# Separate SBUF buffers for the decays of GpSimd's scan steps

## Chip, cores and metric

The kernel runs on one NeuronCore of a Trainium2 chip. The metric is device time in microseconds from one launch to its end, the median of several runs on the chip. The engines are TensorE (PE; its weight loads are shown as PEld), VectorE (DVE), ScalarE (ACT), GpSimd (POOL) and SyncE (SP), which issues transfers.

## The reference

Two layers over x of 4 sequences x 256 tokens x 256 features in float32: attention, a mixture of 32 experts with 4 chosen, a bidirectional state space layer, and a feed-forward layer whose weights come from a table of 16 values. The change is in the third, in the selective scan: a decay dA, a recurrence over the tokens, and a sum over 16 states, for 512 channels, once forward and once from the last token to the first. Cut to what matters:

```python
def _selective_scan(xi, dt, Bm, Cm, A, D):
    def step(h, inp):
        dt_t, B_t, C_t, x_t = inp
        dA = jnp.exp(dt_t[..., None] * A)
        h = dA * h + (dt_t * x_t)[..., None] * B_t[:, None, :]
        y = jnp.einsum('bds,bs->bd', h, C_t)
        return (h, y)
    ...
    return jnp.swapaxes(ys, 0, 1) + xi * D
...
fwd = _mamba(h, ...)
bwd = _mamba(jnp.flip(h, 1), ...)
r = fwd + jnp.flip(bwd, 1) + h
```

## The kernel before

The program runs the layers one after the other; the state space layer is the function mamba. Its scan is cut into 256 steps (STEPS). A step is one state of one block of 128 channels over 512 tokens, which are two sequences: a tile of 128 partitions x 512 elements, tokens along the free axis. 64 steps make a segment (4 channel blocks x 16 states): segments 0 and 1 are the two halves of the tokens forward, 2 and 3 backward. 32 steps make a pair (PSTEP): two channel blocks b = 0 and 1 in turn, n % 2, over the 16 states.

Step n passes through the engines like this.
- SyncE loads the rows of B and C for a state, spread over all partitions, into rings of 3 and 5 buffers (rows_B, rows_C).
- GpSimd multiplies u by the row of B for two steps at once (L2080, tile uB, 128x1024, ring of 3, UPAIRS).
- ScalarE makes the decay, exp(dt * A) (L2182, tile da, 128x510), and, where it is needed, writes zeros into the first token of both sequences (L2181, 128x2), so that the scan starts anew there. da is a ring of three PSUM banks (DABUF), taken by step number n % 3.
- VectorE scans: h = da * h + uB along the tokens. For a step whose product GpSimd makes, the result goes to SBUF (L2295, tile hS, ring of 4); otherwise in place, into the da bank (L2298).
- The product with the row of C: VectorE makes hV from the da bank one step later (L2197, ring of 4), or GpSimd makes hP from hS (L2090, ring of 3).
- TensorE adds hV or hP up in two PSUM banks ya (L2323).

on_pool(n) says which product GpSimd makes: within 32 steps, those with n % 32 % 7 of 1, 3 or 5, except in the last four (LATE): 12 of 32, 96 in all. GpSimd's order is uB of a pair of steps r, then hP of those of the steps 2r - 4 and 2r - 3 that are its own. pool_steps(n) and vector_steps(n) count the steps of either kind before n.

All orders are written out by hand, with semaphores. ScalarE may write the da bank of step n when step n - 3 has let it go: a GpSimd step with its scan (s_sc), a VectorE step only with its product (s_hv). The zero column is left out where the bank last held a GpSimd step of the same direction (stays), as that scan did not overwrite it. GpSimd's uB waits for the scan two steps short of three pairs back (s_sc), its hP for the scan of its step.

Beside the steps, each engine has a program of side work (the projections of the next segment, the gates, the outputs), each piece due at a step number, the numbers after yield. VectorE's is side_vector; input_vector there makes u out of a PSUM bank (L1990), and ScalarE's keep_dt waits for it. c.over(name, shape, under) places a tile over the memory of another one that is no longer in use.

Of the kernel before, what the change touches and what calls it, by code (L numbers as in the profile page):

```python
# [24 lines left out]
P = 128  # L25
D = 256
KC = D // P
NSEQ, SEQ = 4, 256
# [1243 lines left out]
STEPS = NSEG * SSTEP  # L1272
LASTPAIR = STEPS // PSTEP - 1
BROWS, CROWS = 3, 5
UPAIRS, CBUF, PBUF, DABUF, HBUF = 3, 4, 3, 3, 4
LATE = 4

AHEAD = 2
# [29 lines left out]
def on_pool(n):  # L1308

    return n % PSTEP % 7 in (1, 3, 5) and n % PSTEP < PSTEP - LATE  # L1310
# [7 lines left out]

def vector_steps(n):
    return n - pool_steps(n)  # L1320


def place(n):
# [44 lines left out]
def mamba(c, g, dram, wt, ws, acc, hh, hl, xn, sc, first_weights):  # L1368
# [30 lines left out]
    with ExitStack() as ctx:  # L1399
# [591 lines left out]

        def side_vector(e, seg):
            k = seg + 1
            yield 17 if seg else 10
            input_vector(e, seg, 2)
            if k == NSEG:
                yield 24
                out_vector(e, seg - 1, 0)
            yield 28
            input_vector(e, seg, 3)  # L2000
            if seg == 0:
                yield 51
                split_vector(e, 0)
                yield 55
                split_vector(e, 1)
                yield 58
                input_vector(e, k, 0)
                yield 59
                input_vector(e, k, 1)
                split_vector(e, 2)  # L2010
                yield 62
                split_vector(e, 3)
                return
            if k < NSEG:
                yield 33
                out_vector(e, seg - 1, 0)
            yield 42
            out_vector(e, seg - 1, 1)
            if k < NSEG:
                yield 58  # L2020
                input_vector(e, k, 0)
                yield 59
                input_vector(e, k, 1)


# [1 line left out]
        with nc.Block() as block:  # L2027
# [65 lines left out]
            @block.scalar  # L2093
            def _(e):
                def root(h):
                    b = slice(h * HB, (h + 1) * HB)
                    e.wait_ge(s_va, h + 1)
                    e.activation(sm[:, 1, b], sm[:, 0, b], ACT.Sqrt).then_inc(s_sd, 1)

                def features(h):  # L2100
                    for k in range(KC):
                        e.wait_ge(s_tp, KC * h + k + 1)
                        e.activation(g.feat[:, k, half_of(h)], TB[h][k][:, :], ACT.Copy).then_inc(s_ft, 1)

                def gelu(h, m):
                    hs = half_of(h)
                    e.wait_ge(s_in, KC * h + m + 1)
                    e.activation(acc[:, m, hs], INB[h][m][:, :], ACT.Gelu, bias=wt.b_in[:, m:m + 1]).then_inc(s_h, 1)
                    e.wait_ge(s_h, KC * h + m + 1)
                    e.activation(hh[:, m, hs], acc[:, m, hs], ACT.Copy).then_inc(s_hh, 1)  # L2110

                root(0)
                e.preload_act_table_set("gelu_and_others")
                features(0)
                gelu(0, 0)
                gelu(0, 1)
                e.preload_act_table_set("sqrt_and_others")
                root(1)
                e.preload_act_table_set("gelu_and_others")
                e.wait_ge(s_pad, 3)  # L2120
                e.wait_ge(ws[0].ready, ws[0].count)

                def take(m):
                    e.wait_ge(s_x, m + 1)
                    if m >= 2:
                        e.wait_ge(s_cs, (DCONV - 1) * (m - 1))
                    e.activation(raw[:, m % 2, :, PADC:PADC + SEQ], by_seq(XB[m % 2][:, :]), ACT.Copy).then_inc(s_raw, 1)
                    e.activation(xi[:, 0, m, :], XB[m % 2][:, :], ACT.Identity, bias=ws[0].cvb[:, m:m + 1],
                                 scale=ws[0].cvw[:, m, PADC:DCONV]).then_inc(s_tap, 1)

                def silu(m):
                    e.wait_ge(s_cs, (DCONV - 1) * (m + 1))
                    e.activation(xi[:, 0, m, :], xi[:, 0, m, :], ACT.Silu).then_inc(s_xi, 1)

                def silu_gate(m):
                    e.wait_ge(s_z, m + 1)
                    e.activation(sz[:, 0, m, :], GZ[0][m][:, :], ACT.Silu).then_inc(s_zc, 1)

                take(0)
                take(1)  # L2140
                features(1)
                gelu(1, 0)
                take(2)
                gelu(1, 1)
                take(3)
                e.preload_act_table_set("silu_and_others")
                silu(0)
                silu(1)
                silu(2)
                silu(3)  # L2150
                silu_gate(0)
                silu_gate(1)
                e.preload_act_table_set("natural_log_exp_and_others")
                for i, w in enumerate(ws):
                    e.wait_ge(w.ready, w.count)
                    e.activation(w.A[:, :, :], w.A[:, :, :], ACT.Exp).then_inc(s_A, 1)
                    e.wait_ge(s_A, 2 * i + 1)
                    e.activation(w.A[:, :, :], w.A[:, :, :], ACT.Copy, scale=-1.0).then_inc(s_A, 1)
                first_dt_scalar(e)
                side = None  # L2160
                for n in range(STEPS):
                    seg, pair, d, b, r = place(n)
                    if n % SSTEP == 0:
                        if side:
                            side.finish()
                        side = Side(side_scalar(e, seg))
                        e.wait_ge(s_A, 4)
                    if n % PSTEP < 2:
                        e.wait_ge(s_dtc, DB * seg + d + 1)
                    if n >= DABUF:  # L2170
                        if on_pool(n - DABUF):
                            e.wait_ge(s_sc, n - DABUF + 1)
                        else:
                            e.wait_ge(s_hv, vector_steps(n - DABUF + 1))
                    to, first = by_seq(da[n % DABUF][:, :]), 0 if seg < 2 else SEQ - 1
                    rest = slice(1, SEQ) if seg < 2 else slice(0, SEQ - 1)


                    stays = n >= DABUF and on_pool(n - DABUF) and place(n - DABUF)[0] // 2 == seg // 2
                    if not stays:  # L2180
                        e.activation(to[:, :, first], sc.zero[:, :], ACT.Copy).then_inc(s_da, 1)  # L2181
                    e.activation(to[:, :, rest], by_seq(dt[:, d, :])[:, :, rest], ACT.Exp,  # L2182
                                 scale=ws[seg // 2].A[:, d, r % DS:r % DS + 1]).then_inc(s_da, 2 if stays else 1)
                    if n == 0:
                        keep_dt(e, 0, 1)
                    side.advance(n % SSTEP)
                side.finish()

            @block.vector
            def _(e):  # L2190
                def product(n):
                    k, r = vector_steps(n), place(n)[4]
                    e.wait_ge(s_rc[r % CROWS], 16 * (r // CROWS + 1))
                    if k >= CBUF:
                        e.wait_ge(s_av, k - CBUF + 1)
                    e.wait_ge(s_sc, n + 1)
                    e.tensor_tensor(hV[:, k % CBUF, :], da[n % DABUF][:, :], RC[:, r % CROWS, :],  # L2197
                                    ALU.mult).then_inc(s_hv, 1)

                def gate(pair, b):  # L2200
# [77 lines left out]
                for n in range(STEPS):  # L2278
# [8 lines left out]
                    e.wait_ge(s_da, 2 * n + 2)  # L2287
                    e.wait_ge(s_ub, r + 1) if n else e.wait_ge(s_uf, 1)
                    way = slice(None) if seg < 2 else slice(None, None, -1)
                    a = da[n % DABUF]  # L2290
                    if on_pool(n):
                        k = pool_steps(n)
                        if k >= HBUF:
                            e.wait_ge(s_hp, k - HBUF + 1)
                        e.tensor_tensor_scan(hS[:, k % HBUF, way], a[:, way], uB[:, r % UPAIRS, b, way], 0.0,  # L2295
                                             ALU.mult, ALU.add).then_inc(s_sc, 1)
                    else:
                        e.tensor_tensor_scan(a[:, way], a[:, way], uB[:, r % UPAIRS, b, way], 0.0,  # L2298
                                             ALU.mult, ALU.add).then_inc(s_sc, 1)
                    if n and not on_pool(n - 1):  # L2300
# [381 lines left out]
def build(nc, dram, out):  # L2682
    with ExitStack() as ctx:
# [68 lines left out]
        with ExitStack() as mm:  # L2752
# [8 lines left out]
            def in_place(name, shape, dt=F32):  # L2761
# [20 lines left out]
            sc.parts = [g.rows0,  # L2782
                        nc.alloc_sbuf_tensor_at("rows_sum1", parts, F32, offset=c.at[sc.hV.name])]
            sc.zero = c.sb(mm, "zero", [P, NHS])
            sc.dtr, sc.e1 = c.over("dtr", [P, HALF], g.feat), c.over("e1", [P, 2, HALF], g.feat, skip=8 * HALF)
            sc.bcr = c.over("bcr", [2 * DS, HALF], g.feat, skip=12 * HALF)

# [3 lines left out]
                out_weights(nc.sync, dram, "fm", sc)  # L2791

            hh, hl = (c.sb(mm, n, [P, KC, T], F32R) for n in ("hh", "hl"))
            xn = c.over("ln3_xn", [P, NB, D], sc.u)
            mamba(c, g, dram, wt, [wf, wb], acc, hh, hl, xn, sc, first_weights)
        finish(c, g, out, wt, acc, lh, ll)
# [69 lines left out]
```

## Time and profile before

| | us |
|---|---|
| median of 3 runs | 926.2 |
| lowest and highest run | 926.14, 929.97 |
| profiled execution, its own time | 933.29 |
| profiled execution, span from first to last instruction | 931.6 |

The profile is of one execution. Its span is the time from the first to the last instruction of the program; the execution's own time has the little around that. Busy times are the time in which an engine has an instruction running; idle time is put down to the group of instructions that ran after it, with what ended it. A scan stage of some 437 us lies between 417 and 854 us of the span.

### The profile page before, as it was taken

To read this page: it belongs to the slowest core of one execution; us is meant where nothing else is said; L and a number is where in the kernel's file an instruction comes from. 1 tells how busy PE (TensorE), PEld (TensorE's weight loads), DVE (VectorE), ACT (ScalarE), POOL (GpSimd) and SP (SyncE) were. 2 spreads that over 40 slices of the span, in tenths; PEclk is the share of its full clock that TensorE was granted. 3 is DMA by queue.
4 is the path that set the end of the run, shared out by engine and by line. 5 is a ranking of instruction groups with operands and counts; after the bars stand their busy time and mean duration, and the time that the engine had idled before them with its cause. 6 is when DMAs were issued, how large, how long until landed. Compare 5 with 4: busy or idle time off the path is not lost. (4 is left out here: it accounts for less than half of the span.)

```text
span 931.6 us, 13473 instructions
## 1 busy us (share of the span) xinstructions
PE 763.1 (82%) x3802; PEld 498.8 (54%) x3802; DVE 762.8 (82%) x1261; ACT 541.9 (58%) x1299; POOL 655.5 (70%) x454
## 2 busy tenths in 40 slices
PE   4889886899999994787868788786988757777998
PEld 2566654466666661435544455455645544422786
DVE  3588867578899895749989899998999989999743
ACT  1588854444444441676688776676875776552332
POOL 3178852477777771239989989999998999995000
PEclk9899999899999996998988699889998988899999
DMA  4000008698889836116557656566556656552001
GB/s 116 1 1 1 0 18 315 258 414 300 311 292 344 310 100 208 47 48 172 155 148 200 165 128 161 181 142 164 142 166 171 158 154 155 171 155 66 1 1 46
DMA packets 67347, 141.77 MB, mean 152 GB/s; under 512 B 12688, under 2 KB 23312, under 8 KB 65104
## 3 DMA queue, kind: packets, MB, share of 16 engines
q1 hardware_dynamic: 56432, 117.62, 42.2%
q0 software_dynamic: 6048, 18.59, 5.6%
q10 hardware_dynamic: 4800, 4.78, 1.5%
q8 instruction: 28, 0.46, 0.2%
q14 instruction: 39, 0.32, 0.1%
HBM read 129.92 MB, written 11.04 MB: 151 GB/s over the span
## 5 line engine op out<-in xcount | busy, mean ns | idle before, releaser
L2080 POOL TENSOR_TENSOR uB<-u,rows_B 128x1024 f32<-128x1024 f32 x127 | 298.1, 2356 | 0.1
L2298 DVE TENSOR_TENSOR_SCAN da<-da,uB 128x512 f32<-128x512 f32 x160 | 193.0, 1220 | 20.9 <-ACT da L2182 18.8
L2323 PE MATMUL ya<-ident,hV 128*128 128x128 f32 x560 | 98.6, 307 | 48.6 <-DVE hV L2197 48.6
L2090 POOL TENSOR_TENSOR hP<-hS,rows_C 128x512 f32<-128x512 f32 x96 | 121.8, 1269 | 19.0 <-DVE hS L2295 12.5
L2323 PEld LDWEIGHTS ya<-ident,hV 128*128 128x128 f32 x560 | 73.8, 157 | 100.5 <-DVE hV L2197 71.8
L2295 DVE TENSOR_TENSOR_SCAN hS<-da,uB 128x512 f32<-128x512 f32 x96 | 115.5, 1203 | 7.6 <-issue 3.9
L2197 DVE TENSOR_TENSOR hV<-da,rows_C 128x512 f32<-128x512 f32 x160 | 106.6, 667 | 0.9 <-DMA rows_C<-bc_rows 0.9
L1232 PE MATMUL gups<-wring,xT 128*128 128x448 f32 x252 | 105.6, 542 | 0.0
L2181 ACT ACTIVATE da<-zero 128x2 f32<-128x2 f32 x160 | 27.7, 173 | 128.2 <-DVE hV L2197 127.6
L1140 POOL DMA_INDIRECT xg<-x_rows,li x63 | 71.7, 1138 | 39.0 <-issue 16.7
L1147 POOL DMA_INDIRECT y_rows<-y,yi x63 | 69.8, 1109 | 22.4 <-issue 17.1
L2182 ACT ACTIVATE da<-dt,fm_A 128x510 f32<-128x510 f32 x128 | 85.0, 674 | 0.0
L2182 ACT ACTIVATE da<-dt,bm_A 128x510 f32<-128x510 f32 x128 | 84.5, 674 | 0.0
L1069 DVE SCALAR_TENSOR_TENSOR lutw<-eq,lutb,lutw 128x865 f32<-128x865 bf16 x75 | 83.5, 1113 | 0.0
L372 POOL TENSOR_TENSOR prob<-prob,ri 128x1024 f32<-128x1024 f32 x32 | 60.6, 1893 | 22.9 <-DVE ri L535 22.9
L606 ACT ACTIVATE prob<-sps,mx 128x256 f32<-128x256 f32 x128 | 58.9, 478 | 7.3 <-DVE mx L531 7.2
L1232 PEld LDWEIGHTS gups<-wring,xT 128*128 128x128 f32 x252 | 47.8, 191 | 27.3 <-issue 23.8
L2323 PEld LDWEIGHTS ya<-ident,hP 128*128 128x128 f32 x336 | 44.6, 151 | 22.7 <-issue 20.2
L2323 PE MATMUL ya<-ident,hP 128*128 128x128 f32 x336 | 55.2, 291 | 0.0
L531 DVE TENSOR_REDUCE mx<-sps 128x4 f32<-128x1024 f32 x32 | 39.1, 1221 | 13.9 <-PE sps L436 12.8
L881 ACT ACTIVATE y<-yps 128x256 f32<-128x256 f32 x63 | 24.1, 383 | 44.1 <-DMA y_rows<-y,yi 27.5
L1429 PE MATMUL side<-hh,wh_in 128*128 128x512 f32 x56 | 31.6, 564 | 15.7 <-ACT raw L1650 8.9
(423 smaller groups left out, 1685.0 us busy)
## 6 DMA issues: line engine op xcount, KB each, us to landing
rows_B<-bc_rows SPq DMA_DIRECT2D x128, 256.0 KB, 3.7
rows_C<-bc_rows SPq DMA_DIRECT2D x128, 256.0 KB, 4.3
wring<-in_moe_own SPq DMA_DIRECT2D x31, 704.0 KB, 5.9
wring<-in_moe_two SPq DMA_DIRECT2D x16, 1024.0 KB, 14.2
rows_sum<-y_rows SPq DMA_DIRECT2D x6, 512.0 KB, 8.4
lut_i<-in_lut_idx SPq DMA_DIRECT2D x1, 2160.0 KB, 8.5
x<-in_x SPq DMA_DIRECT2D x4, 256.0 KB, 3.6
x_rows<-xnw ACTq DMA_DIRECT2D x1, 1024.0 KB, 14.7
```

What stands on the lines that cost most here:

```text
L372: e.tensor_tensor(prob[:, u % NP, :, :], prob[:, u % NP, :, :], ri[:, u, :].unsqueeze(2).broadcast_to([P, GROUPS, SEQ]), ALU.mult).then_in ...
L1069: e.scalar_tensor_tensor(part, eq[:, n % 4, 0:LCH], g.lutb[:, l:l + 1], part, ALU.mult, ALU.add).then_inc(s_ad, 1)
L1140: e.indirect_dma_start(xg[:, t % XG, :], None, dram["xs"], bass.IndirectOffsetOnAxis(ap=li[:, t:t + 1], axis=0)).then_inc(s_xg[t % XG], 16)
L1147: e.indirect_dma_start(dram["ys"], bass.IndirectOffsetOnAxis(ap=ri[:, t:t + 1], axis=0), y[:, t % YB, :], None).then_inc(s_sc[t % YB], 16)
L1232: mm = e.matmul(gups[:, t % 2, 0:BOTH], xT[:, t % 2, k * P:(k + 1) * P], both[k], start=k == 0, stop=k == KC - 1)
L2080: e.tensor_tensor(uB[:, r % UPAIRS, :, :], u[:, d:d + 2, :], RB[:, r % BROWS, :].unsqueeze(1).broadcast_to([P, 2, HALF]), ALU.mult).then_i ...
L2090: e.tensor_tensor(hP[:, k % PBUF, :], hS[:, k % HBUF, :], RC[:, row % CROWS, :], ALU.mult).then_inc(s_hp, 1)
L2182: e.activation(to[:, :, rest], by_seq(dt[:, d, :])[:, :, rest], ACT.Exp, scale=ws[seg // 2].A[:, d, r % DS:r % DS + 1]).then_inc(s_da, 2 i ...
L2197: e.tensor_tensor(hV[:, k % CBUF, :], da[n % DABUF][:, :], RC[:, r % CROWS, :], ALU.mult).then_inc(s_hv, 1)
L2295: e.tensor_tensor_scan(hS[:, k % HBUF, way], a[:, way], uB[:, r % UPAIRS, b, way], 0.0, ALU.mult, ALU.add).then_inc(s_sc, 1)
L2298: e.tensor_tensor_scan(a[:, way], a[:, way], uB[:, r % UPAIRS, b, way], 0.0, ALU.mult, ALU.add).then_inc(s_sc, 1)
L2323: mm = e.matmul(ya[n % 2][:, part], at[:, part], g.ident[:, :], start=False, stop=False, is_transpose=True, skip_group_check=True)
```

## The change

The decays of the steps whose product GpSimd makes (on_pool) go to three buffers in SBUF, sc.das, used in turn by the count of such steps. They lie over the memory of w_in, over a part of feat, and in a new tile. The three PSUM banks da are used in turn by VectorE's steps alone. ScalarE waits for the step that had the same buffer last: three GpSimd steps back for its scan, or three VectorE steps back for its product. A zero column is left out where an SBUF buffer was used before in the same direction. The scan of a GpSimd step reads its decay from SBUF, and its result goes to hS as before. Five due steps of VectorE's input_vector are two earlier.

```diff
-UPAIRS, CBUF, PBUF, DABUF, HBUF = 3, 4, 3, 3, 4
+UPAIRS, CBUF, PBUF, DABUF, DSBUF, HBUF = 3, 4, 3, 3, 3, 4
...
+POOL_AT = [n for n in range(STEPS) if on_pool(n)]
...
-            yield 17 if seg else 10
+            yield 15 if seg else 10
             input_vector(e, seg, 2)
...
-            yield 28
+            yield 26
             input_vector(e, seg, 3)
...
-                yield 58
+                yield 56
                 input_vector(e, k, 0)
-                yield 59
+                yield 57
                 input_vector(e, k, 1)
...
-                    if n >= DABUF:
-                        if on_pool(n - DABUF):
-                            e.wait_ge(s_sc, n - DABUF + 1)
-                        else:
-                            e.wait_ge(s_hv, vector_steps(n - DABUF + 1))
-                    to, first = by_seq(da[n % DABUF][:, :]), 0 if seg < 2 else SEQ - 1
+                    stays = False
+                    if on_pool(n):
+                        k = pool_steps(n)
+                        to = by_seq(sc.das[k % DSBUF][:, :])
+                        if k >= DSBUF:
+                            past = POOL_AT[k - DSBUF]
+                            e.wait_ge(s_sc, past + 1)
+                            stays = place(past)[0] // 2 == seg // 2
+                    else:
+                        k = vector_steps(n)
+                        to = by_seq(da[k % DABUF][:, :])
+                        if k >= DABUF:
+                            e.wait_ge(s_hv, k - DABUF + 1)
+                    first = 0 if seg < 2 else SEQ - 1
...
-                    stays = n >= DABUF and on_pool(n - DABUF) and place(n - DABUF)[0] // 2 == seg // 2
...
-                    e.tensor_tensor(hV[:, k % CBUF, :], da[n % DABUF][:, :], RC[:, r % CROWS, :],
+                    e.tensor_tensor(hV[:, k % CBUF, :], da[k % DABUF][:, :], RC[:, r % CROWS, :],
...
-                    a = da[n % DABUF]
                     if on_pool(n):
...
-                        e.tensor_tensor_scan(hS[:, k % HBUF, way], a[:, way], uB[:, r % UPAIRS, b, way], 0.0,
+                        e.tensor_tensor_scan(hS[:, k % HBUF, way], sc.das[k % DSBUF][:, way], uB[:, r % UPAIRS, b, way], 0.0,
                                              ALU.mult, ALU.add).then_inc(s_sc, 1)
                     else:
+                        a = da[vector_steps(n) % DABUF]
                         e.tensor_tensor_scan(a[:, way], a[:, way], uB[:, r % UPAIRS, b, way], 0.0,
...
+            sc.das = [c.over("decay0", [P, HALF], wt.w_in), c.over("decay1", [P, HALF], g.feat, skip=4 * HALF)]
...
+            sc.das.append(c.sb(mm, "decay2", [P, HALF]))
```

## Rows read from the trace of the kernel before

**Rows 1.** The page: span, then busy time, share and instructions of each engine.

```profile
span 931.6 us, 13473 instructions
...
PE 763.1 (82%) x3802; PEld 498.8 (54%) x3802; DVE 762.8 (82%) x1261; ACT 541.9 (58%) x1299; POOL 655.5 (70%) x454
```

**Rows 2.** Busy us (x instructions) by stage, granted clock, DMA: the scan stage.

```profile
core 0: us, PE busy (x) PEld busy (x) DVE busy (x) ACT busy (x) POOL busy (x), PEclk, DMA share, GB/s
...
417.00:854.00 437.00, 336.79 (x1501) 215.23 (x1502) 407.88 (x454) 298.96 (x605) 415.21 (x225) 0.89 0.58 157
```

**Rows 3.** VectorE's groups in 417 to 854 us: busy us, mean ns, idle before.

```profile
L2298 DVE TENSOR_TENSOR_SCAN da<-da,uB 128x512 f32<-128x512 f32 x160 | 193.0, 1220 | 20.9 <-ACT da L2182 18.8 <-POOL uB L2080 1.6
...
L2295 DVE TENSOR_TENSOR_SCAN hS<-da,uB 128x512 f32<-128x512 f32 x96 | 115.5, 1203 | 7.6 <-issue 3.9 <-ACT da L2182 1.9 <-ACT da L2181 0.9
...
L2197 DVE TENSOR_TENSOR hV<-da,rows_C 128x512 f32<-128x512 f32 x160 | 106.6, 667 | 0.9 <-DMA rows_C<-bc_rows 0.9
...
L1990 DVE TENSOR_TENSOR u<-side,xi 128x512 f32<-128x512 f32 x14 | 9.5, 676 | 0.0
```

**Rows 4.** ScalarE's groups in 417 to 854 us, same columns.

```profile
L2182 ACT ACTIVATE da<-dt,fm_A 128x510 f32<-128x510 f32 x128 | 85.0, 674 | 0.0
...
L2181 ACT ACTIVATE da<-zero 128x2 f32<-128x2 f32 x159 | 27.5, 173 | 128.1 <-DVE hV L2197 127.6
...
L1763 ACT ACTIVATE e<-e 128x512 f32<-128x512 f32 x14 | 8.7, 624 | 0.0
...
L1768 ACT ACTIVATE side<-e 128x512 f32<-128x512 f32 x14 | 8.2, 584 | 0.0
```

**Rows 5.** GpSimd's groups in 417 to 854 us, same columns.

```profile
L2080 POOL TENSOR_TENSOR uB<-u,rows_B 128x1024 f32<-128x1024 f32 x127 | 298.1, 2356 | 0.1
L2090 POOL TENSOR_TENSOR hP<-hS,rows_C 128x512 f32<-128x512 f32 x96 | 121.8, 1269 | 19.0 <-DVE hS L2295 12.5 <-PE ya L2323 4.5 <-issue 2.0
```

**Rows 6.** GpSimd in order of time: start us, duration us, instruction.

```profile
502.20 1.27 POOL L2090 TENSOR_TENSOR hP<-hS,rows_C 128x512 f32<-128x512 f32 x1
503.44 2.35 POOL L2080 TENSOR_TENSOR uB<-u,rows_B 128x1024 f32<-128x1024 f32 x1
505.76 1.27 POOL L2090 TENSOR_TENSOR hP<-hS,rows_C 128x512 f32<-128x512 f32 x1
```

**Rows 7.** GpSimd's two lines of the stage: duration ns min/median/max.

```profile
L2080 POOL TENSOR_TENSOR uB<-u,rows_B x127: 2332/2355/2395, 418.4 to 847.7; 128x1024 f32<-128x1024 f32 x127
...
L2090 POOL TENSOR_TENSOR hP<-hS,rows_C x96: 1256/1267/1293, 423.1 to 850.0; 128x512 f32<-128x512 f32 x96
```

**Rows 8.** Lines L2059 and L2217 (ns min/median/max), then both in order of time.

```profile
L2059 POOL TENSOR_SCALAR skip_diag<-ident,fm_Dv x4: 647/1347/1463, 374.5 to 377.9; 128x128 f32<-128x128 f32 x4
...
L2217 DVE TENSOR_TENSOR x<-x,rows_sum x8: 1210/1226/1227, 363.2 to 378.9; 128x1024 f32<-128x1024 f32 x8
...
374.49 4.76 POOL L2059 TENSOR_SCALAR skip_diag<-ident,fm_Dv 128x128 f32<-128x128 f32 x4 [13.69 <-DMA fm_Dv<-in_fm_D]
...
375.13 2.79 POOL L2059 TENSOR_SCALAR skip_diag<-ident,fm_Dv 128x128 f32<-128x128 f32 x2
...
374.91 5.20 DVE L2217 TENSOR_TENSOR x<-x,rows_sum 128x1024 f32<-128x1024 f32 x4
```

**Rows 9.** Lines L346, L2063 and L2251 (ns min/median/max), then in order of time.

```profile
L346 POOL TENSOR_TENSOR x<-x,bout x1: 4506/4506/4506, 19.7 to 19.7; 128x2048 f32<-128x2048 f32 x1
...
L2063 POOL TENSOR_TENSOR x<-x,b_out x1: 5414/5414/5414, 402.6 to 402.6; 128x2048 f32<-128x2048 f32 x1
...
L2251 DVE TENSOR_TENSOR hl<-acc,hh x4: 680/682/683, 382.1 to 403.0; 128x512 fp32r<-128x512 f32 x4
...
402.38 1.28 DVE L2251 TENSOR_TENSOR hl<-acc,hh 128x512 fp32r<-128x512 f32 x2
402.62 5.41 POOL L2063 TENSOR_TENSOR x<-x,b_out 128x2048 f32<-128x2048 f32 x1 [23.37 <-DVE conv_diag L2272]
```

## The prediction, made before the change was run

> **What bounds the kernel now.** I read the engine table first [rows 1]: VectorE is busy for 762.8 us of the 931.6 us span and GpSimd for 655.5 us, but both shares are averages over unlike stages. The table by stage [rows 2] isolates the selective scan, 417 to 854 us, the only stage that the change touches. Of these 437 us GpSimd is busy for 415.2 (idle 21.8), VectorE for 407.9 (idle 29.1), and ScalarE for 299.0. So two engines are close to full, and GpSimd is the fuller one.
>
> Next the groups of instructions of the stage. VectorE's are 160 scans of its own steps, 96 scans of GpSimd's steps (I call these P-scans) and 160 products [rows 3]. Its idle time sits before the scans: 18.8 + 1.9 + 0.9 = 21.6 us of it ended when ScalarE delivered a decay. ScalarE is not short of time: it sat idle for 127.6 us ahead of the zero column of a decay, until a product of VectorE gave the bank back [rows 4]. This is the ring of three banks that the change relaxes. GpSimd's are 127 double products uB and 96 products hP [rows 5]; hP waited for 12.5 us for the P-scan in front of it. In the order of time GpSimd runs without a gap: from uB to hP 2.32 us, from hP to uB 1.24 us [rows 6]. For 32 steps that makes 16 x 2.32 + 12 x 1.24 = 52.0 us, and for eight such pairs 416, which is the 415.2 of the table.
>
> **The change part by part.**
>
> *The ring.* ScalarE no longer shares three banks among all steps. At best the 21.6 us of VectorE's waits go. They are worth less than that: GpSimd's 415.2 us of work stay, and its idle time before was 21.8. The wait for P-scans (12.5) can shrink with VectorE's lateness, the rest (21.8 - 12.5 = 9.3) has other causes. So without any new cost the stage would end near 415.2 + 9.3 = 424.5, a gain of 12.5, and at the very most of 21.8.
>
> *ScalarE's writes.* 96 decays go to SBUF in place of PSUM. The nearest pair of rows are two ScalarE functions of 128x512 out of one SBUF tile: 624 ns into SBUF, 584 ns into PSUM [rows 4]. 96 x 0.04 = 3.8 us, and six more zero columns (three after the start and three after the change of direction; 173 ns each) 1.0 us. Both are covered by ScalarE's 437 - 299 = 138 us of slack. Without that cover they would cost 4.8.
>
> *The moved input products.* VectorE's products u come two steps earlier, some 3 to 4 us. The 14 of the stage show 0.0 us of idle time before them [rows 3], so their operand, which comes by way of ScalarE, was there; ScalarE now runs further ahead. Behind a product that waits stands VectorE's next scan, and behind that GpSimd's hP. If each were 3 us late it would be 14 x 3 = 42 us; I take zero. No transfer is moved, and SyncE's rows go past the same waits as before.
>
> *The operands of the P-scans.* This decides. Until now each scan reads its decay from PSUM and only uB from SBUF. After the change a P-scan reads both inputs from SBUF, while GpSimd, which is busy for 95% of the stage, reads two SBUF inputs itself. As it is, the scans leave GpSimd alone: uB takes 2332 to 2395 ns and hP 1256 to 1293 ns over the whole stage [rows 7]. But two other places show VectorE instructions with both inputs in SBUF beside GpSimd. Ahead of the stage GpSimd's four small products of the skip diagonals began at 374.49; the first took 647 ns (the second began at 375.13), and once VectorE added x and rows_sum, both in SBUF, a GpSimd product took 1347 ns at the median, one for each of VectorE's instructions, whose pitch is 5.20 / 4 = 1.30 us. VectorE was not slowed: 1210 to 1227 ns over all eight, of which four ran before GpSimd's began [rows 8]. And GpSimd's sum of x and b_out took 5414 ns where the same shape took 4506 earlier; it began at 402.62, in the midst of two VectorE differences of SBUF operands that ended at 402.38 + 1.28 = 403.66, with their usual 680 to 683 ns [rows 9]. GpSimd lost 0.908 us of 1.04 us of overlap, 87%. So GpSimd stands still while such an instruction runs.
>
> Then P-scans and GpSimd's products can't overlap, and they are added: 96 x 1.203 = 115.5 us. Bounds from the rows: 87% of it, 100.5, when a part of GpSimd's start is hidden, and nothing if a scan behaves otherwise (a rival). I take the whole, since in most places nothing can be hidden. By hand: GpSimd runs uB; a P-scan runs; hP needs its result and only then starts; the next uB follows, and by its end VectorE has done a product and a PSUM scan (0.67 + 1.22 us, inside hP and uB) and stands before the next P-scan. Per 14 steps this gives 7 x 2.32 + 6 x 1.24 + 6 x 1.20 = 30.9 us in place of 23.9 (437 / 256 x 14), and no engine hides it.
>
> Sum: 415.2 of GpSimd's own work + 115.5 + 9.3 of its other idle time = 540 us for the stage, 103 more than 437. (The 12.5 us of waiting for P-scans are not counted again; they are part of the 115.5.) VectorE keeps up: if it meets GpSimd's instruction at a random point, the rest of it is (16 x 2.32² + 12 x 1.24²) / (2 x 52.0) = 1.0 us on average, and 407.9 + 96 = 504 is under 540. The profiled execution, 933.3 us with 931.6 of span, would go to 1036; the median of the runs shown, 926.2, to **1029**. The likeliest case's own range: 415.2 + 100.5 + 0 idle = 516 gives +79 and 1005; 415.2 + 115.5 + 21.8 idle + 11 (half of a PSUM scan's 1.22 us lost in each of the 18 stretches of 14 steps, where uB itself has to wait for such a scan) = 563.5 gives +126.5 and 1053.
>
> The rows show one order only, VectorE first and GpSimd held. The Trainium skill, "SBUF — State Buffer", section "Who interferes with whom", says that the two engines share a pair of ports, that a VectorE instruction with two SBUF inputs contends with a GpSimd instruction that reads SBUF, and that whichever comes second is blocked for the whole of the other. By it the opposite order costs VectorE the rest of GpSimd's instruction; the sum by the rule is the 540 above as long as that rest is the mean one, and more if it is a whole uB (rival three).
>
> **The rivals.**
>
> *One: a scan does not hold GpSimd up, and the change brings what it is for.* For it: no row shows a scan with two SBUF inputs beside GpSimd, and the waits for ScalarE are real. Against it: a sum and a difference on VectorE do hold up a product and a sum on GpSimd [rows 8, 9]. The stage would take 424.5, the kernel 914 (905 to 926). It is decided by a small price: 12.5 us of gain are used up when a P-scan costs GpSimd 12.5 / 96 = 0.13 us, a ninth of its length.
>
> *Two: GpSimd is slowed and not stopped.* A P-scan takes 1203 ns for 512 elements, 2.35 ns each; the sum of [rows 8] 1226 ns for 1024, 1.20 ns each. If what holds GpSimd up is each single read, a scan leaves it half of the time: 96 x 0.6 = 58, the stage 415.2 + 58 + 9.3 = 482.5, the kernel 972 (955 to 1000). No row speaks against it; in both rows the instruction that holds GpSimd up reads without a pause. The Trainium skill, "SBUF — State Buffer", section "Who interferes with whom", calls it an exclusive lock and not a throttle; by that rule this case does not occur and the time is that of the 540 us stage.
>
> *Three: VectorE is held longer than the mean.* If every P-scan found a uB just begun, VectorE's chain would be 407.9 + 96 x 2.32 = 631, and the kernel 926 + 194 = 1120; halfway from 540 it is 1075. Against it: hP always waits for its P-scan, so GpSimd leaves the way free at least there.
>
> *Four: the bank is not freed any earlier.* ScalarE's wait for the product remains for the 160 steps of VectorE. This changes only the small gain, which the sum does not contain.
>
> **How the numbers follow.** Full hold-up (1005 to 1053) 0.74, two 0.10, one with four 0.10, three 0.06. The range 965 to 1070 leaves out one, the lower part of two and the upper part of three, under 2 in 10. A measurement of this kernel can tell about 0.5%, 4.6 us, from no change. Faster by more than that: 0.08, most of rival one; within it 0.02; slower: two, three and the likeliest, 0.90.
>
> **What would show it.** In the changed profile the scan stage should take some 540 us. P-scans should show durations well over 1.2 us where they came second, uB over 2.4 and hP over 1.3 us, spread instead of narrow, where GpSimd did; ScalarE's waits for VectorE's products should be much smaller than 127.6 us before; VectorE's own PSUM scans should stay at 1.22. If uB and hP stay within the spans of [rows 7] and the P-scans at 1.2, the step on the operands is wrong, and the time falls to rival one's. If uB stretches by about 0.6 us for a scan beside it, rival two holds.

## The result, and the profile after

Over the timed runs the changed kernel takes 1008.4 us (median; 1005.5 to 1010.4) and the kernel before 929.7 (926.1 to 931.7). The ratio is 1.085, with an interval of 1.0835 to 1.0873: slower by 79 us. The forecast was 1029 us: 103 us slower, added to the 926.2 us of the first runs.

The page of the changed kernel: span, then busy time of each engine.

```profile
span 1006.5 us, 13467 instructions
...
PE 783.7 (78%) x3802; PEld 503.0 (50%) x3802; DVE 859.5 (85%) x1261; ACT 542.5 (54%) x1305; POOL 726.9 (72%) x454
```

The table by stage, with the columns of [rows 2]. The scan stage now ends at 929 us.

```profile
417.00:929.00 512.00, 355.10 (x1496) 217.03 (x1495) 501.27 (x453) 296.50 (x602) 480.75 (x222) 0.86 0.50 134
929.00:1006.50 77.50, 69.72 (x360) 54.84 (x358) 45.06 (x117) 22.69 (x40) 0.00 (x0) 0.99 0.04 14
```

Against [rows 2] the stretch is 75 us longer. The stage itself, from its first scan to the end of its last, grew from 435.7 us (417.4 to 853.1) to 514.4 (413.6 to 928.0), by 79 us; the stretch misses its first 3.4. Within the stretch VectorE is busy for 93.4 us more and idle for 10.7 in place of 29.1; GpSimd is busy for 65.5 more and idle for 31.3 in place of 21.8. The groups say which instructions it is; the first three are VectorE's, then GpSimd's two and ScalarE's zero columns (busy us, mean ns, idle before).

```profile
L2304 DVE TENSOR_TENSOR_SCAN hS<-decay,uB 128x512 f32<-128x512 f32 x96 | 213.5, 2224 | 4.9 <-issue 2.6
L2308 DVE TENSOR_TENSOR_SCAN da<-da,uB 128x512 f32<-128x512 f32 x160 | 191.2, 1211 | 6.6 <-ACT da L2192 6.6
L2207 DVE TENSOR_TENSOR hV<-da,rows_C 128x512 f32<-128x512 f32 x160 | 105.8, 662 | 0.0
...
L2083 POOL TENSOR_TENSOR uB<-u,rows_B 128x1024 f32<-128x1024 f32 x127 | 313.8, 2480 | 1.3 <-DVE da L2308 1.3
L2093 POOL TENSOR_TENSOR hP<-hS,rows_C 128x512 f32<-128x512 f32 x96 | 175.7, 1830 | 25.6 <-DVE hS L2304 24.3
L2191 ACT ACTIVATE da<-zero 128x2 f32<-128x2 f32 x160 | 27.3, 171 | 183.7 <-DVE hV L2207 183.3
```

The P-scans went from 1203 to 2224 ns; VectorE's own scans and products stayed as in [rows 3]. hP went from 1269 to 1830 ns and uB from 2356 to 2480, against [rows 5]. A blocked instruction does not show as idle time before it. It shows as a longer instruction, so an engine can seem busy while it stands: the two engines have 159 us more busy time here for the same work. The durations (ns, min/median/max) show how:

```profile
L2304 DVE TENSOR_TENSOR_SCAN hS<-decay,uB x96: 1198/2220/3310, 414.9 to 917.2; 128x512 f32<-128x512 f32 x96
L2083 POOL TENSOR_TENSOR uB<-u,rows_B x127: 2332/2356/3293, 414.6 to 921.1; 128x1024 f32<-128x1024 f32 x127
L2093 POOL TENSOR_TENSOR hP<-hS,rows_C x96: 1256/2180/2284, 420.2 to 923.4; 128x512 f32<-128x512 f32 x96
```

GpSimd's instructions either keep the old time or are some 0.92 us longer. The mean of hP, 1830, lies 0.6 of the way from 1269 to 2180, which makes 58 of 96 long ones; that of uB 0.13 of the way from 2356 to 3280, 17 of 127. The P-scans lie between 1198 and 3310. The shortest is no longer than one that reads PSUM, so the SBUF operand alone costs nothing; the longest is 2.1 us over it, just under a whole uB. In the order of time (start us, duration us), VectorE first, then GpSimd:

```profile
596.27 1.21 DVE L2308 TENSOR_TENSOR_SCAN da<-da,uB 128x512 f32<-128x512 f32 x1
597.40 2.81 DVE L2304 TENSOR_TENSOR_SCAN hS<-decay,uB 128x512 f32<-128x512 f32 x1
600.14 0.66 DVE L2207 TENSOR_TENSOR hV<-da,rows_C 128x512 f32<-128x512 f32 x1
...
596.79 2.34 POOL L2083 TENSOR_TENSOR uB<-u,rows_B 128x1024 f32<-128x1024 f32 x1
599.09 2.19 POOL L2093 TENSOR_TENSOR hP<-hS,rows_C 128x512 f32<-128x512 f32 x1
601.24 2.35 POOL L2083 TENSOR_TENSOR uB<-u,rows_B 128x1024 f32<-128x1024 f32 x1
```

The P-scan begins at 597.40 behind a uB that runs until 599.13, and ends at 600.21, 1.08 us after it. The hP that GpSimd began at 599.09 then ends at 601.28, 1.07 us after the P-scan. The place is typical. All 96 P-scans began while a GpSimd instruction ran, and 87 of them ended 1.06 to 1.10 us after that instruction did; the other nine, which began in its last 0.07 us or together with it, took 1.20 us. The PSUM scan at 596.27 took its usual 1.21 us beside the same uB.

### The profile page after: what moved, and what is told of

It is laid out like the page before. It is cut to its first block and busy times, and to the rows that moved or that the text cites. A ratio compares the mean times of both kernels' runs of the same rounds, so it can differ in the third digit from the quotient of the medians.

```text
span 1006.5 us, 13467 instructions
## 1 busy us (share of the span) xinstructions
PE 783.7 (78%) x3802; PEld 503.0 (50%) x3802; DVE 859.5 (85%) x1261; ACT 542.5 (54%) x1305; POOL 726.9 (72%) x454
## 5 line engine op out<-in xcount | busy, mean ns | idle before, releaser
L2083 POOL TENSOR_TENSOR uB<-u,rows_B 128x1024 f32<-128x1024 f32 x127 | 313.8, 2480 | 1.3 <-DVE da L2308 1.3
L2304 DVE TENSOR_TENSOR_SCAN hS<-decay,uB 128x512 f32<-128x512 f32 x96 | 213.5, 2224 | 4.9 <-issue 2.6
L2093 POOL TENSOR_TENSOR hP<-hS,rows_C 128x512 f32<-128x512 f32 x96 | 175.7, 1830 | 25.6 <-DVE hS L2304 24.3
L2333 PE MATMUL ya<-ident,hV 128*128 128x128 f32 x560 | 105.4, 321 | 112.7 <-DVE hV L2207 112.6
L2191 ACT ACTIVATE da<-zero 128x2 f32<-128x2 f32 x160 | 27.3, 171 | 183.7 <-DVE hV L2207 183.3
L1140 POOL DMA_INDIRECT xg<-x_rows,li x63 | 69.2, 1098 | 36.9 <-issue 14.6
L1147 POOL DMA_INDIRECT y_rows<-y,yi x63 | 73.4, 1165 | 21.2 <-issue 18.3
L2333 PE MATMUL ya<-ident,hP 128*128 128x128 f32 x336 | 57.5, 299 | 0.0
L2192 ACT ACTIVATE da<-dt,bm_A 128x510 f32<-128x510 f32 x80 | 53.9, 674 | 0.0
L2192 ACT ACTIVATE da<-dt,fm_A 128x510 f32<-128x510 f32 x80 | 53.9, 674 | 0.0
L1455 PE MATMUL side<-raw,conv_diag 128*128 128x512 f32 x72 | 38.3, 614 | 2.1 <-ACT side L1667 2.1
```

The costliest lines, as they stand in the source:

```text
L1140: e.indirect_dma_start(xg[:, t % XG, :], None, dram["xs"], bass.IndirectOffsetOnAxis(ap=li[:, t:t + 1], axis=0)).then_inc(s_xg[t % XG], 16)
L1147: e.indirect_dma_start(dram["ys"], bass.IndirectOffsetOnAxis(ap=ri[:, t:t + 1], axis=0), y[:, t % YB, :], None).then_inc(s_sc[t % YB], 16)
L2083: e.tensor_tensor(uB[:, r % UPAIRS, :, :], u[:, d:d + 2, :], RB[:, r % BROWS, :].unsqueeze(1).broadcast_to([P, 2, HALF]), ALU.mult).then_i ...
L2093: e.tensor_tensor(hP[:, k % PBUF, :], hS[:, k % HBUF, :], RC[:, row % CROWS, :], ALU.mult).then_inc(s_hp, 1)
L2304: e.tensor_tensor_scan(hS[:, k % HBUF, way], sc.das[k % DSBUF][:, way], uB[:, r % UPAIRS, b, way], 0.0, ALU.mult, ALU.add).then_inc(s_sc, 1)
L2333: mm = e.matmul(ya[n % 2][:, part], at[:, part], g.ident[:, :], start=False, stop=False, is_transpose=True, skip_group_check=True)
```

## The experiments

Theory A is that of the prediction: a P-scan with two SBUF inputs and a GpSimd instruction that reads SBUF exclude each other. Theory B is that the cost lies in the rest of the change: ScalarE's writes to SBUF, the order of the rings, the due steps.

**One operand from PSUM.** Everything of the change stays except the operand that the P-scan reads.

```diff
-                    e.wait_ge(s_da, 2 * n + 2)
+                    e.wait_ge(s_da, 2 * n + (4 if on_pool(n) else 2))
...
-                        e.tensor_tensor_scan(hS[:, k % HBUF, way], sc.das[k % DSBUF][:, way], uB[:, r % UPAIRS, b, way], 0.0,
+                        e.tensor_tensor_scan(hS[:, k % HBUF, way], da[vector_steps(n) % DABUF][:, way], uB[:, r % UPAIRS, b, way], 0.0,
```

> The changed kernel, with one operand exchanged: ScalarE still writes the decays of GpSimd's 96 steps to the SBUF buffers, but the scan of such a step (P-scan) reads the PSUM bank of the next step's decay in their place. So the numbers that come out belong to other decays; buffers, waits and due steps are those of the change. Theory A (a P-scan with two SBUF inputs and a GpSimd instruction that reads SBUF exclude each other): P-scans fall from 2224 ns back to about 1200, hP from 1830 to about 1270, uB from 2480 to about 2356, and the kernel takes 905 to 930 us, the time before less what the wider rings give (0 to 12.5 us). Theory B (the cost lies in ScalarE's SBUF writes, the rings or the moved due steps): nothing of this changes, 990 us or more.

Measured: 938.2 us, ratio 1.0123 (1.0088 to 1.0157). The P-scans and GpSimd's two groups:

```profile
L2304 DVE TENSOR_TENSOR_SCAN hS<-da,uB 128x512 f32<-128x512 f32 x96 | 115.7, 1205 | 33.6 <-ACT da L2192 29.7 <-issue 2.0 <-ACT decay L2192 1.1
...
L2083 POOL TENSOR_TENSOR uB<-u,rows_B 128x1024 f32<-128x1024 f32 x127 | 298.4, 2358 | 0.2 <-DVE da L2308 0.2
L2093 POOL TENSOR_TENSOR hP<-hS,rows_C 128x512 f32<-128x512 f32 x96 | 122.1, 1272 | 26.1 <-DVE hS L2304 22.1 <-PE ya L2333 4.0
```

All three durations are back, with ScalarE's SBUF writes, rings and due steps in place: theory B falls for all but 10 us. The time missed its range of 905 to 930 by 8 us. The likely reason, not tried by itself, is the test's own wait: a P-scan now needs the decay of the next step. VectorE's waits for decays come to 31.7 us in place of 21.6, and 30.8 of them stand ahead of the P-scans. So this run does not say what the rings are worth.

**A third of the steps.** A list gives each step its buffer; IN_SBUF chooses 32 of the 96.

```diff
+IN_SBUF = lambda n: n % PSTEP % 7 == 3 and on_pool(n)
...
+                    past = PAST[n]
+                    to, stays = by_seq(decay(n)[:, :]), False
```

> The changed kernel, but only one in three of GpSimd's steps (those with n % 32 % 7 equal to 3, 32 of 96) has its decay in SBUF; the other 64 take the three PSUM banks in turn with VectorE's steps. Theory A: each P-scan with two SBUF inputs costs the same, (78.7 + up to 12.5) / 96 = 0.8 to 0.95 us, so 26 to 30 us for 32 of them, less part of the gain of the wider ring: 945 to 962 us. Theory B: the cost of rings and due steps is there whole or not at all, about 1005 or about 930.

Measured: 959.4 us, ratio 1.0346 (1.0311 to 1.0381), 31 us over the 928.3 of before in the same runs, 0.97 us for each of 32. The two kinds of P-scan stand side by side in one kernel:

```profile
L2320 DVE TENSOR_TENSOR_SCAN hS<-da,uB 128x512 f32<-128x512 f32 x64 | 76.9, 1202 | 4.0 <-ACT da L2207 1.8 <-ACT da L2208 1.2 <-POOL uB L2104 0.6
L2320 DVE TENSOR_TENSOR_SCAN hS<-decay,uB 128x512 f32<-128x512 f32 x32 | 71.9, 2247 | 4.1 <-ACT da L2207 1.8 <-ACT da L2208 1.2 <-issue 1.1
```

The same line of code takes 1202 ns from PSUM and 2247 from SBUF. The cost goes roughly with the count of such scans: 0.97 us for each of 32 and 0.82 for each of the 96 of the change, the due steps (next run) included in both.

**The due steps alone.** The five moved numbers of the diff, put into the kernel before.

```diff
-            yield 17 if seg else 10
+            yield 15 if seg else 10
...
```

> The kernel before, with only the five due steps of VectorE's input products moved two steps earlier. Theory A: no difference that can be measured, within 0.5% (the step of the prediction that took zero). Theory B: a part of the cost, over 1% slower, with idle time ahead of the products u where there was 0.0 us.

Measured: 931.6 us, ratio 1.0039 (1.0017 to 1.0061), about 3.6 us (1.6 to 5.7). Idle time ahead of the products u went from 11.7 to 14.2 us over the span. The prediction took zero; it is small and not zero.

**Other order of the PSUM banks.** The kernel before, with the bank that is let go first.

```diff
-                    to, first = by_seq(da[n % DABUF][:, :]), 0 if seg < 2 else SEQ - 1
...
+    rings, freed = {True: [], False: []}, lambda n: n if on_pool(n) else n + 1.5
...
+            past = min(rings[here], key=freed)
```

> The kernel before with all decays in the three PSUM banks, but each step takes the bank that VectorE lets go first (a GpSimd step's bank with its scan, a VectorE step's with its product) in place of the bank n % 3. No scan has two SBUF inputs. It tries for the gain that the change was after at no cost of ports: if ScalarE's late decays (21.6 us of VectorE's waits) come from the order in which banks are taken, 914 to 925 us (ratio 0.985 to 0.997); if they come from three banks being too few in any order, 926 to 932 (0.997 to 1.003). Theory A has no part in it; under theory B, where new rings cost by themselves, slower than 1.01.

Measured: 927.6 us, ratio 0.9994 (0.9967 to 1.0021), no difference. VectorE still waits 18.0 us for decays in front of its own scans. This order wins nothing either.

**The rings without the hold-up.** Two runs belong together. In the first, the changed kernel's P-scans read a column of zeros and the PSUM bank of the scan before, for which they must wait; the second is the kernel before with that wait alone.

```diff
+                    if on_pool(n):
+                        e.wait_ge(s_sc, n)
...
-                        e.tensor_tensor_scan(hS[:, k % HBUF, way], sc.das[k % DSBUF][:, way], uB[:, r % UPAIRS, b, way], 0.0,
+                        e.tensor_tensor_scan(hS[:, k % HBUF, way], sc.zero[:, 0:1].broadcast_to([P, HALF]), da[(vector_steps(n) - 1) % DABUF][:, way], 0.0,
```

> The changed kernel with P-scans that read one SBUF operand: their decay operand is a column of zeros in SBUF, spread over the tokens, and their second operand, in place of uB, is the PSUM bank that VectorE scanned one step before. So the 96 results are other numbers. ScalarE still fills the SBUF buffers, and rings, waits and due steps are those of the change, but a P-scan also waits for the scan before it, whose price e7_scan_wait measures by itself. Theory A: P-scans at about 1.2 us, hP near 1270 ns, uB near 2356 ns, and no hold-up. To be compared with e7_scan_wait: the prediction's first step (wider rings give up to 12.5 us) wants it 5 to 12.5 us faster than that run; if the rings are worth nothing, the two are within 4 us of each other.

> The kernel before, with one more wait: each P-scan waits until the scan ahead of it has finished, in place of starting behind it without a pause. The measure for e6_rings_no_port. Both theories: 96 pauses of 0.1 to 0.17 us, so 930 to 946 us, less if VectorE's idle time takes some of them up.

Measured: 926.6 us, ratio 0.9992 (0.9965 to 1.0019), and 933.5 us, ratio 1.0064 (1.0036 to 1.0092). In the first, the P-scans take 1216 ns (second line below), and uB (2362) and hP (1275) keep their old lengths. The difference of the medians is 6.8 us: the rings do give something when nothing holds the P-scans up, about half of the 12.5 that the prediction allowed. It is what is left after the moved due steps, which the first run has and the second has not. VectorE's own scans show the gain; their idle time is the last column, of the first run and then of the second:

```profile
L2310 DVE TENSOR_TENSOR_SCAN da<-da,uB 128x512 f32<-128x512 f32 x160 | 192.0, 1217 | 12.1 <-ACT da L2192 11.3 <-POOL uB L2083 0.7
L2306 DVE TENSOR_TENSOR_SCAN hS<-zero,da 128x512 f32<-128x512 f32 x96 | 116.7, 1216 | 7.9 <-POOL uB L2083 2.4
```

```profile
L2300 DVE TENSOR_TENSOR_SCAN da<-da,uB 128x512 f32<-128x512 f32 x160 | 192.5, 1219 | 18.5 <-ACT da L2182 17.8 <-POOL uB L2080 0.7
```

**uB in two halves.** The changed kernel with shorter instructions on GpSimd.

```diff
-                        e.tensor_tensor(uB[:, r % UPAIRS, :, :], u[:, d:d + 2, :],
-                                        RB[:, r % BROWS, :].unsqueeze(1).broadcast_to([P, 2, HALF]),
+                        e.tensor_tensor(uB[:, r % UPAIRS, 0, :], u[:, d, :], RB[:, r % BROWS, :], ALU.mult)
+                        e.tensor_tensor(uB[:, r % UPAIRS, 1, :], u[:, d + 1, :], RB[:, r % BROWS, :],
                                         ALU.mult).then_inc(s_ub, 1)
```

> The changed kernel with each double product uB (128x1024, 2.36 us) made by two instructions of 128x512 (1.26 us each). Theory A, exclusion for the whole of an instruction: a P-scan can then wait no longer than 1.26 us, so its longest falls from 3310 to about 2470 ns and its mean from 2224 to about 1800; GpSimd has 128 x 0.16 = 20 us more work; 985 to 1020 us. If what holds a P-scan up is not the instruction that runs (a share of the reads, say), its mean stays near 2200 and the kernel takes 1015 to 1035 us.

Measured: 1018.5 us, ratio 1.0982 (1.0949 to 1.1014). The P-scans and GpSimd's three groups:

```profile
L2304 DVE TENSOR_TENSOR_SCAN hS<-decay,uB 128x512 f32<-128x512 f32 x96 | 186.2, 1940 | 16.6 <-ACT da L2191 7.5 <-issue 6.6 <-ACT da L2192 1.3
...
L2084 POOL TENSOR_TENSOR uB<-u,rows_B 128x512 f32<-128x512 f32 x127 | 207.2, 1631 | 0.0
L2083 POOL TENSOR_TENSOR uB<-u,rows_B 128x512 f32<-128x512 f32 x127 | 200.3, 1577 | 0.0
L2093 POOL TENSOR_TENSOR hP<-hS,rows_C 128x512 f32<-128x512 f32 x96 | 124.9, 1302 | 1.2 <-DVE hS L2304 1.2
```

The time lies where both ranges of the expectation overlap and decides nothing. The mean of the P-scans fell by 0.28 us, as exclusion wants, though less than expected (1940, not 1800). The longest was 4.2 us, where the expectation allowed no more than 2.47; the last section comes back to it. GpSimd is without idle time here, and over its free times (1270 and 1272 ns) it lost 127 x (0.361 + 0.307) + 96 x 0.03 = 88 us, 0.91 for each of the 96 P-scans. VectorE's shorter waits bought nothing: GpSimd had some 23 us more of its own work (two instructions of 1270 ns in place of one of 2356), and VectorE's own scans now waited 19.3 us for its uB.

**The other way round.** The 160 steps of VectorE in SBUF, GpSimd's 96 in PSUM.

```diff
+IN_SBUF = lambda n: not on_pool(n)
```

> The changed kernel the other way round: the decays of VectorE's 160 steps lie in the three SBUF buffers (and are scanned in place there), those of GpSimd's 96 steps in the three PSUM banks. Now 160 scans and 160 products of VectorE have two SBUF inputs and the P-scans one. Theory A: P-scans go back to 1.2 us, the other 320 instructions each wait for part of a GpSimd instruction, of 1.0 us on average if at a random point: VectorE's chain 408 + 320 x 1.0 = 728, so 1150 to 1260 us. If the change's cost has to do with GpSimd's steps alone (hS, hP and their order), 930 us or less.

Measured: 1183.8 us, ratio 1.2759 (1.2712 to 1.2806), within the range of theory A.

```profile
L2324 DVE TENSOR_TENSOR_SCAN decay<-decay,uB 128x512 f32<-128x512 f32 x160 | 359.5, 2262 | 1.4 <-ACT decay L2208 1.4
L2223 DVE TENSOR_TENSOR hV<-decay,rows_C 128x512 f32<-128x512 f32 x160 | 218.8, 1368 | 0.0
L2320 DVE TENSOR_TENSOR_SCAN hS<-da,uB 128x512 f32<-128x512 f32 x96 | 114.9, 1197 | 0.0
```

The slow scans have changed places: now the P-scans take 1197 ns and VectorE's own 2262. The products too are longer than 667, since they have come to read two SBUF inputs. So the cost does not belong to GpSimd's steps; it follows where the operands lie.

**SBUF only ahead of long waits.** Two versions that might beat both: the kernel before, its due steps kept, with the P-scan at n % 32 equal to 1 in SBUF, first in all eight pairs, then in the six where a long wait for ScalarE follows.

```diff
+IN_SBUF = lambda n: n % PSTEP == 1 and 0 < n // PSTEP < LASTPAIR
```

> The kernel before with the decay of one GpSimd step in each pair (n % 32 equal to 1, 8 of 96) in an SBUF buffer, the other 88 and VectorE's in the three PSUM banks in turn; due steps as before. A try for a version that beats both: the long waits for ScalarE (2.2 to 3.7 us, six of them) stand two steps behind these steps, where ScalarE has its activations of 128x2048. Theory A: 8 P-scans cost 8 x 0.97 = 8 us by the run with a third of them; the gain is at most the 16.5 us of the six waits and more likely one step of ScalarE's lead in each, 6 x 1.2 = 7: 922 to 932 us, within 0.5% of before.

> As e9_first_only, but without the two P-scans in SBUF (in the first and the last pair) behind which no long wait for ScalarE stood: 6 of 96. Theory A, by e9_first_only's P-scans (3068 ns, so 1.87 us of waiting each): 2 x 1.87 = 3.7 us less than that run, 921 to 926 us, ratio to before 0.993 to 0.998.

Measured: 926.4 us, ratio 0.9992 (0.9969 to 1.0016), and 926.4 us, ratio 0.9975 (0.9953 to 0.9997). The first, scans from PSUM banks and the eight from SBUF:

```profile
L2324 DVE TENSOR_TENSOR_SCAN da<-da,uB 128x512 f32<-128x512 f32 x160 | 192.8, 1218 | 6.3 <-ACT da L2208 4.5 <-POOL uB L2104 1.3
...
L2320 DVE TENSOR_TENSOR_SCAN hS<-decay,uB 128x512 f32<-128x512 f32 x8 | 24.5, 3068 | 0.1
```

The waits of VectorE's own scans for ScalarE fell from 18.8 to 4.5 us, so eight steps in SBUF relieve VectorE of most of its waits for decays. But each of the eight stood 1.87 us behind GpSimd on average (3068 against 1203 ns), 15 us in all, and it is a draw. With six it is 0.25% faster, at the edge of what can be told.

## Why the prediction came out as it did

*The operands of the P-scans.* Direction and mechanism held: the runs with one operand exchanged, with a third of the steps and with the roles exchanged each show it. What failed is a size: "I take the whole, since in most places nothing can be hidden", 96 x 1.203 = 115.5 us. Measured in the changed profile, GpSimd's instructions grew by 15.7 + 53.9 = 69.6 us and it waited for P-scans for 24.3, together 93.9. The prediction's pattern let hP always wait for its own P-scan. That happened 20 times, at 1.2 us each. In the other 75 places GpSimd's next instruction was free to go and stood behind a P-scan; it lost 0.92 us there, 77% of the scan. At the place shown above the P-scan ended 1.08 us after uB, not 1.20, and hP 1.07 us after the P-scan, not 1.27: it looks as if each does its first 0.1 to 0.2 us while it still waits for the other, which no run tried by itself. So "in most places nothing can be hidden" was the step that was wrong. The 87% of [rows 9], 100.5 us, was the better guide, and still too much.

*The sum.* With 69.6 + 24.3 in place of 115.5, and 7.0 us of other idle time (31.3 - 24.3) in place of 9.3, it reads 415.2 + 69.6 + 24.3 + 7.0 = 516 us, 79 more than 437. That is the 79 us of the medians and of the stage. It is bookkeeping of GpSimd's time and no test of its own, but it shows which term was mis-sized: the others came out within 2.3 us. The prediction let GpSimd's chain set the stage and VectorE keep up with room to spare. VectorE ended with 501 us busy in the stretch and only 10.7 idle, less than GpSimd's 31.3, so it had hardly any room left.

*VectorE's waits.* The mean rest of GpSimd's instruction was worked out as 1.0 us for a random point; the P-scans grew by 2224 - 1203 = 1021 ns. That the two agree so well is in part luck: in the trace the instruction in front of a P-scan had 1.16 us left on average, and 0.14 us of that was won back.

*The ring.* At most 12.5 us, and not in the sum on top; 6.8, net of the due steps, by the pair of runs without the hold-up. In the changed kernel VectorE's waits for decays fell from 21.6 to 8.2 us (6.6 and 1.6 ahead of its two kinds of scan), but the time was no longer there to be won.

*The due steps* were taken at zero and cost about 3.6 us alone in the kernel before. *ScalarE's writes* took 708 ns into SBUF in place of 674, and no run shows a cost of them.

*What was to be seen.* The two values of uB and hP, the longer P-scans and the steady PSUM scans were as said, and the stage took 514 us where 540 was said. One sign was wrong: ScalarE's waits for products were to be much smaller than 127.6 us, and they are 183.3. ScalarE still waits for VectorE's banks, and VectorE has become slower. Even without the hold-up, in the first run of the pair on the rings, they are 100.4.

*The rivals.* One would need a P-scan that leaves GpSimd alone; the same line of code at 1202 and 2247 ns rules it out. Two, a sharing of reads, wants 0.6 us lost for each scan; GpSimd's instructions have 0.92 more or nothing, and 87 of the 96 P-scans end a fixed 1.08 us after the GpSimd instruction in front of them. Three occurs in single scans, the longest with 3310 ns, and does not set the mean of 2224; its counter-argument, that hP always waits, was wrong all the same. Four holds in so far as ScalarE's waits for products remain, and has no weight in the time.

## What to carry to other kernels

Before an operand of a VectorE instruction moves from PSUM to SBUF, count its SBUF inputs: with a second one, and GpSimd reading SBUF nearly all of the time, each such instruction here cost about 0.9 us on an engine that had none to spare. Price it from any place of the trace where the two kinds already meet, and look for the price in the durations, since a blocked instruction counts as busy. A wait that is long in total is worth only what the fullest engine leaves free: 127.6 us of ScalarE's waiting were worth 7.

## What the runs showed of the hardware that was not expected

A VectorE instruction that waits is not always the next to go. In the run with a third of the steps one P-scan took 6.86 us. VectorE comes first, then GpSimd, in the order of time:

```profile
636.91 6.86 DVE L2320 TENSOR_TENSOR_SCAN hS<-decay,uB 128x512 f32<-128x512 f32 x1 [0.60 <-ACT da L2208]
...
639.11 1.26 POOL L2114 TENSOR_TENSOR hP<-hS,rows_C 128x512 f32<-128x512 f32 x1
640.34 2.35 POOL L2104 TENSOR_TENSOR uB<-u,rows_B 128x1024 f32<-128x1024 f32 x1
643.91 1.28 POOL L2114 TENSOR_TENSOR hP<-hS,rows_C 128x512 f32<-128x512 f32 x1 [1.22 <-issue]
```

It began behind a uB that ended at 639.14. Two more GpSimd instructions ran at their usual length, and only when GpSimd stopped at 642.69, for the hP that needs this very scan, did it go on; it ended 1.08 us later, at 643.77. The run with uB in halves has one of 4.2 us, and in the last two runs two of the eight and two of the six P-scans (3.50 to 3.60 us) were passed over by a whole uB. At the handover shown of the changed kernel (599.1) it was VectorE that went first, and so it was at all others there. What decides between the two was not tried. The Trainium skill, "SBUF — State Buffer", section "Who interferes with whom", says that whichever of the two issues first has the shared ports for its whole instruction, and that the other is blocked. The P-scans of the changed kernel agree with that: none waited longer than 2.1 us, less than one uB of 2.33. The scan of 6.86 us does not: two GpSimd instructions that began after it went first.
